# Whole steps on VectorE in the last group of a scan, half of the updates on TensorE

**Profile.** How to read it: one execution, slowest core, us unless ns; L and a number is a source line. 1 busy time by engine, 2 the same in 40 slices (tenths; PEclk the granted TensorE clock), 3 DMA queues, 4 the chain that set the end, 5 groups by cost and what they waited for, 6 DMA issues and landing times.

```text
span 2117.3 us, 38711 instructions
## 1 busy us (share of the span) xinstructions
PE 1928.0 (91%) x14628; PEld 1295.9 (61%) x14628; DVE 1671.2 (79%) x2915; ACT 1112.3 (53%) x2456; POOL 558.4 (26%) x494
## 2 busy tenths in 40 slices
PE   7888788889999999999999999999999977788897
PEld 5788678766666666666666666666666643222222
DVE  3465566589888888988888888888988886688885
ACT  3334433356556666666665556666666654333331
POOL 0121212123333223223333333223223222212121
PEclk9999989999999999999999999999999998899998
DMA  7011111157776667766667766677666678454541
GB/s 284 21 56 37 32 31 44 48 156 205 196 193 185 185 193 204 192 190 191 195 190 200 200 189 184 182 192 208 192 192 190 184 205 219 144 171 144 163 147 62
DMA packets 129321, 338.67 MB, mean 160 GB/s; under 512 B 27488, under 2 KB 28512, under 8 KB 128240
## 3 DMA queue, kind: packets, MB, share of 16 engines
q1 hardware_dynamic: 129136, 336.20, 55.8%
HBM read 301.80 MB, written 34.34 MB: 159 GB/s over the span
## 4 chain that ended last, share of the span: by engine, by line
PE 60%; DVE 20%; ACT 9%; issue 7%; DMA 2%; SPq 0%; POOL 0%; DVEq 0%; ACTq 0%; POOLq 0%
PE pi L963 18%; PE pa L1150 10%; PE pa L963 10%; DVE ring L723 6%; PE py L1062 5%; PE pa L970 5%; DVE xc L831 4%; DVE ring L750 3%; ACT prob L561 3%; ACT xc L580 2%; PE ps L956 2%; DMA xb<-xn_d 2%; PE pi L1138 2%; PE ps L1011 2%; PE ps L988 2%
## 5 line engine op out<-in xcount | busy, mean ns | idle before, releaser
L723 DVE CUSTOM_DVE_ANT_0 ring<-ring,xb,top 128x1024 f32<-128x1024 f32 x384 | 543.4, 1415 | 8.4 <-ACT xb L524 6.8
L524 ACT ACTIVATE xb<-xb,bq 128x1024 f32<-128x1024 f32 x384 | 437.2, 1145 | 86.4 <-DMA xb<-xn_d 85.3
L1062 PE MATMUL py<-ring,c_bd 128*32 128x512 f32 x2048 | 261.4, 618 | 30.5 <-DVE ring L723 29.7
L430 POOL TENSOR_TENSOR prob<-prob,rinv 128x512 f32<-128x512 f32 x128 | 134.1, 1051 | 582.0 <-DVE rinv L793 582.0
L963 PE MATMUL pi<-xn_t,w 128*128 128x128 f32 x2048 | 255.4, 286 | 27.5 <-DVE xn_t L778 24.3
L963 PEld LDWEIGHTS pi<-xn_t,w 128*128 128x128 f32 x2048 | 249.9, 202 | 42.8 <-DVE xn_t L778 28.0
L831 DVE SCALAR_TENSOR_TENSOR xc<-xr,cvec,xc 128x128 f32<-128x128 f32 x768 | 257.6, 401 | 0.4 <-ACT xc L580 0.3
L1150 PE MATMUL pa<-w_out,z_t 128*128 128x512 f32 x512 | 243.5, 614 | 0.7 <-ACT z_t L536 0.7
L561 ACT ACTIVATE prob<-ps,nmax 128x128 f32<-128x128 f32 x512 | 177.7, 357 | 2.6 <-DVE nmax L787 2.6
L1150 PEld LDWEIGHTS pa<-w_out,z_t 128*128 128x128 f32 x512 | 92.2, 192 | 124.7 <-issue 123.6
L1062 PEld LDWEIGHTS py<-ring,c_bd 128*32 128x32 f32 x2048 | 51.2, 110 | 166.0 <-issue 134.1
(11 more groups left out here) (149 smaller groups left out, 3151.8 us busy)
## 6 DMA issues: line engine op xcount, KB each, us to landing
xb<-xn_d SPq DMA_DIRECT2D x384, 512.0 KB, 4.7
xb<-xn_d SPq DMA_DIRECT2D x128, 256.0 KB, 3.6
xn_d<-xn_tok SPq DMA_DIRECT2D x128, 128.0 KB
zb<-xn_d SPq DMA_DIRECT2D x32, 512.0 KB, 5.0
x_tok<-in_x SPq DMA_DIRECT2D x32, 256.0 KB, 2.7
s_res<-in_cond SPq DMA_DIRECT2D x32, 256.0 KB, 3.4
s_res<-in_x_t SPq DMA_DIRECT2D x32, 256.0 KB, 6.7
x_d<-thg SPq DMA_DIRECT2D x128, 64.0 KB
```

Source lines behind the costliest of these rows:

```text
L430: nc.gpsimd.tensor_tensor(prob[:, j], prob[:, j], rinv[:, 4 * j:4 * j + 4, None].to_broadcast([P, 4, T]), ALU.mult).then_inc(s_pr, 1)
L524: nc.scalar.activation(xb[buf][:], xb[buf][:], ACT.Copy, scale=bq[e % 2][:, s:s + 1]).then_inc(s_u, 1)
L723: nc.vector._custom_dve(bass.dve_ops.TENSOR_ADD_SAT, out=ring[:, entry(j, s), :], in0=ring[:, entry(j, s - 1), :], in1=xb[step % XBUF][:], ...
L1062: last = nc.tensor.matmul(py[32 * col:32 * col + 32, H * half:H * half + H], c_bd[j % 2][:, s, :], ring[:, entry(j, s), H * half:H * half ...
```

**Timings so far.**

| what | value |
|---|---|
| median of 3 runs | 2118.57 us (2117.47 to 2127.03) |
| the profiled execution | 2119.27 us |
| its span | 2117.3 us |
| PE busy | 1928.0 us (91%) |
| DVE busy | 1671.2 us (79%) |
| ACT busy | 1112.3 us (53%) |
| POOL busy | 558.4 us (26%) |
| chain that ended last | PE 60%, DVE 20%, ACT 9%, issue 7%, DMA 2% |

**Reference program.**

```python
Bm, Cm, dt = jnp.split(xn @ W_xproj.T, 3, axis=-1)
dt = jnp.tanh(dt @ W_dt.T + b_dt) * 0.01
Ad = 1.0 + dt * A                                  # A = -tanh(A_log), 16 states
Bd = Bm * jnp.minimum(jnp.linalg.norm(xn, axis=-1, keepdims=True), 1.0)
def step(h, inputs):                               # h: [sequence, 16, 1024]
    ad, bd, xt, ct = inputs
    h = jnp.clip(h * ad[:, :, None] + bd[:, :, None] * xt[:, None, :], -10.0, 10.0)
    yt = jnp.einsum('bd,bdh->bh', ct, h)
    return (h, yt)
y = ys + D * xn
return y * jax.nn.silu(gate) @ W_out.T
```

**Change tried.** In the last group VectorE does whole steps of 1024 columns again. In each four steps the first two take their update from PSUM: four matmuls (two steps by two halves) write four adjoining banks, now one tile `ps` of 2048 columns, of which a step reads 1024. The other two take it from loaded rows, scaled by ScalarE, as in the earlier groups. Loads are therefore numbered apart from steps (`rows_of`, `load_of`). The block of x for the matmuls holds both halves of two of each four steps. B's coefficients, their block-diagonal form and its turning come three slots earlier, and the first updates of a block are made at the end of the block before it.

```diff
+        def rows_of(load):
+            k = load - BT * LAST
+            return load if k < 0 else BT * LAST + 4 * (k // 2) + 2 + k % 2
+        def load_of(step):
+            k = step - BT * LAST
+            return step if k < 0 else BT * LAST + 2 * (k // 4) + k % 4 - 2
...
             def one(i, s):
                 step = BT * (i - L_SCAN) + s + AHEAD
-                if 0 <= step < BT * LAST:
+                if 0 <= step < BT * LAST + 2:
                     x_rows(step)
-                if step == BT * LAST:
-                    sp.wait_ge(s_xst, 64 * NB)
-                    for k in range(XBUF):
-                        half_x_rows(step + k)
-                if BT * LAST <= step < BT * NJ - XBUF:
-                    half_x_rows(step + XBUF)
+                if BT * LAST + 2 <= step < BT * NJ and step % 4 == 2:
+                    for load in (load_of(step), load_of(step + 1)):
+                        if load + 2 < BT * LAST + 8 * GB:
+                            x_rows(load + 2)
...
-                    if step == BT * LAST - 1:
-                        for k in range(3):
-                            half_update(BT * LAST + k)
-                    if BT * LAST <= step < BT * NJ - 3:
-                        half_update(step + 3)
+                    if BT * LAST <= step < BT * NJ and s % 2 == 0:
+                        update(step + 1 if s % 4 == 0 else step)
+                    if i >= TAIL and s == 14 and active(i, L_DER):
+                        turned_b(i - L_DER)
...
-                dve.wait_ge(s_u, step + 1)
+                if j >= LAST and s % 4 < 2:
+                    dve.wait_ge(s_up, 4 * ((step - BT * LAST) // 4) + 2 * (s % 4) + 2)
+                    u = ps[:, CI * (s % 4):CI * (s % 4) + CI]
+                else:
+                    dve.wait_ge(s_u, load_of(step) + 1)
+                    u = xb[load_of(step) % XBUF][:]
                 dve.wait_ge(s_h, step)
                 nc.vector._custom_dve(bass.dve_ops.TENSOR_ADD_SAT, out=ring[:, entry(j, s), :], in0=ring[:, entry(j, s - 1), :],
-                                      in1=xb[step % XBUF][:], s0=top[par][:, s:s + 1], s1=low[par][:, s:s + 1]).then_inc(s_h, 1)
-            def half_scan(s, j):
...
+                                      in1=u, s0=top[par][:, s:s + 1], s1=low[par][:, s:s + 1]).then_inc(s_h, 1)
             def derived(s, e):
-                if s == 13:
+                if s == (10 if e > LAST else 13):
...
-                at = (6, 9) if j >= LAST else (8, 10)
+                at = (5, 9) if j >= LAST else (8, 10)
...
+            def two_updates(j, q):
+                if q == 0:
+                    pe.wait_ge(*emptied("bT", j))
+                    pe.wait_ge(s_xp[j % 2], 32 * ((j - LAST) // 2 + 1))
...
+                if j > LAST or q:
+                    pe.wait_ge(s_h, BT * j + 4 * q - 2)
+                for k in range(4):
+                    h = slice(32 * k, 32 * k + 32)
+                    nc.tensor.matmul(bank[f"ps{k}"], b_t[j % 2][h, q, :], x_pair[j % 2][h, :], start=True, stop=True).then_inc(s_up, 1)
...
             def tail(s, i):
-                if s % 4 == 0 and scanned:
-                    half_update(j, s // 4)
-                if s == 0 and o >= LAST:
-                    half_quad(o, QUADS - 1, 1)
-                elif s == 0:
+                if s == 0:
                     quad(o, QUADS - 1)
-                elif s % 4 == 0 and scanned:
-                    half_quad(j, s // 4 - 1, 1)
+                if s in (4, 8, 12) and scanned:
+                    quad(j, s // 4 - 1)
...
-                if s % 4 == 2 and scanned:
-                    half_quad(j, s // 4, 0)
+                if s in (2, 6, 10) and scanned:
+                    two_updates(j, (s + 2) // 4)
...
+                if s == 13 and active(i, L_DER):
+                    turn_b(i - L_DER)
                 if s in (9, 11, 13, 15):
                     out_part(o, s // 2 - 4)
                 if s == 15 and active(i, L_DER):
-                    turn_b(i - L_DER)
+                    two_updates(j + 1, 0)
```

More of the change, by code:

```diff
@@ L165, in build @@
         b_t = [prob[:, 1 + i] for i in range(2)]
-        x_half = [flat_of(prob_t[:, i]) for i in range(2)]
-        xh = [xb[i % XBUF][:, H * (i // XBUF):H * (i // XBUF) + H] for i in range(2 * XBUF)]
+        x_pair = [flat_of(prob_t[:, i]) for i in range(2)]
         gate = sb("gate", [P, CI])
@@ L175, in build @@
         py = ctx.enter_context(nc.psum_tensor("py", [P, CI], f32))
-        bank = {name: ctx.enter_context(nc.psum_tensor(name, [P, 512], f32)) for name in BANKS}
+        ps = ctx.enter_context(nc.psum_tensor("ps", [P, 2048], f32))
+        bank = {name: ctx.enter_context(nc.psum_tensor(name, [P, 512], f32))[:] for name in ("pa", "pi")}
+        bank.update({f"ps{i}": ps[:, 512 * i:512 * i + 512] for i in range(4)})
         def flat(ap):
@@ L252, in build @@
         s_xb = [sem(f"x_rows_loaded_{i}") for i in range(XBUF)]
-        s_xh = [sem(f"half_x_rows_loaded_{i}") for i in range(2 * XBUF)]
-        s_xhalf = [sem(f"half_x_block_loaded_{i}") for i in range(2)]
+        s_xp = [sem(f"x_of_two_steps_loaded_{i}") for i in range(2)]
         s_bbd = sem("b_blockdiag_ready")
-        s_h0 = sem("step_done_in_first_half")
-        s_y0 = sem("y_quad_of_first_half_in_psum")
-        s_up = sem("half_update_in_psum")
+        s_up = sem("update_in_psum")
         s_u = sem("update_ready")
@@ L305, in _, with x_rows @@
             sp.dma_start(w_out[:], a["w_out"]).then_inc(s_wout, 16)
-            def x_rows(step):
+            def x_rows(load):
+                step = rows_of(load)
                 g, t = divmod(step, T)
-                buf = step % XBUF
-                if t == 0:
+                buf = load % XBUF
+                if t == 0 or load == BT * LAST:
                     sp.wait_ge(s_xst, 64 * GB * (g + 1))
-                sp.wait_ge(s_h, max(step - XBUF + 1, 0))
-                if step < XBUF:
+                sp.wait_ge(s_h, rows_of(load - XBUF) + 1 if load >= XBUF else 0)
+                if load < XBUF:
                     sp.wait_ge(s_table, 1)
@@ L345, in one @@
                         sp.wait_ge(s_up, BT * (e - LAST - 1))
-                    sp.dma_start(x_half[e % 2], xn_d[e // GB, e % GB].rearrange("q r b c -> (q r b) c")[:, H:CI]).then_inc(s_xhalf[e % 2], 16)
+                    for q in range(2):
+                        sp.dma_start(x_pair[e % 2][64 * q:64 * q + 64, :],
+                                     xn_d[e // GB, e % GB, q].rearrange("r b (h c) -> h (r b) c", h=2)).then_inc(s_xp[e % 2], 16)
                 if active(i, L_LN) and i and s == 0:
@@ L388, in one @@
                     g, k = divmod(e, GB)
-                    if s == 11:
+                    if s == (6 if e > LAST else 11):
                         if k == 0:
@@ L448, in derived @@
             def derived(s, e):
[L449 to L455, removed]
+                if s == (11 if e > LAST else 14):
                     pool.wait_ge(s_der, e + 1)
@@ L462, in derived @@
                             pool.wait_ge(*filled("bT", e - 1))
-                        blocks(b_bd.rearrange("p m t -> p (m t)").rearrange("p (s c) -> p s c", c=32), bq[e % 2][:]).then_inc(s_bbd, 1)
+                        for half in range(2):
+                            nc.gpsimd.tensor_tensor(
+                                b_bd.rearrange("p r (q h m) -> p r q h m", q=2, h=2)[:, :, :, half, :],
+                                bq[e % 2][:].rearrange("p (r q) -> p r q", q=4)[:, :, 0:2, None].to_broadcast([P, 4, 2, 32]),
+                                mask[:, :, None, :].to_broadcast([P, 4, 2, 32]), ALU.mult).then_inc(s_bbd, 1)
                     if e >= 2:
                         pool.wait_ge(s_y, QUADS * (e - 1))
-                    blocks(c_bd[e % 2][:], cq[e % 2][:]).then_inc(s_cbd, 1)
+                    nc.gpsimd.tensor_tensor(
+                        c_bd[e % 2][:].rearrange("p (r q) m -> p r q m", q=4),
+                        cq[e % 2][:].rearrange("p (r q) -> p r q", q=4)[:, :, :, None].to_broadcast([P, 4, 4, 32]),
+                        mask[:, :, None, :].to_broadcast([P, 4, 4, 32]), ALU.mult).then_inc(s_cbd, 1)
             def scanned(s, j):
@@ L518, in update @@
             def update(step):
-                buf = step % XBUF
+                load = load_of(step)
+                buf = load % XBUF
                 e, s = divmod(step, BT)
-                if s == 0:
+                if s == (2 if e >= LAST else 0):
                     act.wait_ge(s_der, e + 1)
-                act.wait_ge(s_xb[buf], 16 * (step // XBUF + 1))
+                act.wait_ge(s_xb[buf], 16 * (load // XBUF + 1))
                 nc.scalar.activation(xb[buf][:], xb[buf][:], ACT.Copy, scale=bq[e % 2][:, s:s + 1]).then_inc(s_u, 1)
[L526 to L532, removed]
             def kept(name, n, dst, src):
@@ L541, in v_copy, with turned_b @@
                 kept("v", n, v_tok[:], bank["pa"][:])
```

(33 more changed lines are left out.)

**Forecast.** TensorE was to become the limit at 31.3 us per block, saving 37 us over eight blocks; with perhaps 5 us at the entry, about 42 us less some for an in-order wait gave 2080 us, 8 times in 10 between 2064 and 2100.

**After the run.** Change in run time: -1.6%.

The changed kernel takes 2084.84 us (median of 4 runs, 2080.71 to 2087.91) beside 2118.02 us before (4 runs). The ratio is 0.9835, 95% interval 0.9809 to 0.9861.

What follows compares the result with a forecast made beforehand.

Steps and rivals of the forecast that it cites:

- VectorE's time: Last group: sixteen whole steps take 24.2 us against 31.4 us for half steps, PSUM reads costing no more than SBUF reads.
- The block: Sixteen steps of the last group take 31.3 us, 4.6 us less per block, 37 us over eight.
- The term for the clock: In a last-group block, about 1 us (an estimate) of TensorE's 31.6 us came from slow passes and goes.
- TensorE becomes the limit: In the last group's blocks VectorE needs about 28 us, so TensorE's 31.6 us, its matmuls unchanged in number, sets the length.
- Loads should stay hidden: Last group's loads stay the same in bytes and are issued about eight steps ahead, so they should cost no time.
- The new in-order wait: An unnamed wait, given no size, takes some off the total gain of about 42 us.
- The entry: At the last group's start, the second half step's 8.60 us wait behind ScalarE's scaling goes, worth perhaps 5 us.
- The way to a slower kernel: Last group's whole steps all stretch like one of 2.02 us: 38.5 us per block, 2139 us in all; slower 0.05.

**Why the prediction was right in size and only in part about the limit.**

The forecast was 2080 us, 8 times in 10 between 2064 and 2100 us, and 2084.84 us was measured, 33.2 us less than before. The main cause of the gain is that whole steps free VectorE, in an order of slots that hands the other engines their inputs in time; it takes both. Half steps in the old order take 2120.2 us, half steps in the new order 2111.3 us, whole steps in the old order 2144.2 us, and both together 2084.8 us (the last in another set of runs, beside 2118.0 us). Alone, the new order is worth 0.4% and whole steps cost 1.1%; together they give 1.65%. The new order for half steps did without one part, the first updates at the end of the block before.

**VectorE's time.** The forecast set sixteen whole steps, one block, at 24.2 us against 31.4 us for the half steps, with reading PSUM as cheap as reading loaded rows. That held: but for one step in a block, a whole step took 1.34 us from either. With half steps in the new order VectorE's busy time and its gaps of 0.17 us between dependent steps made 34.7 of a block's 34.79 us, so nothing else could shorten it. With whole steps it is busy for 25.7 us, and with these gaps 27.2 of 30.91 us. With each whole step issued as two instructions of 512 columns, and all else as in the changed kernel, the block took 32.91 us and the kernel 2095.2 us, so the width of the instruction is worth about 10 of the 33 us. What makes up the 16 us between those 2095.2 us and the 2111.3 us of half steps in the new order was not taken apart; gaps between dependent instructions add 3.85 us to a block of the latter and 1.6 us to one of the former, and loads and first updates differ as well.

**The block.** It was forecast at 31.3 us, 4.6 us less than before, and measured at 30.91 us on average, 4.7 us less; eight blocks gave 32.9 + 4.3 = 37.2 us where 37 us were forecast. That the sum came out so well is partly luck. It took 31.6 us of work for TensorE, less 1 us that came from passes at a low clock, plus about 0.7 us of waiting. TensorE was busy for 29.0 us of a block and waited 1.9 us: 1.0 us for the load of the residual x_o, 0.8 us for ScalarE's copy of it and 0.1 us for the gate. The work was set 1.6 us too high and the waiting 1.2 us too low. The term for the clock was about right: before, six of seven blocks ran at a granted clock of 0.95 and took about 1.5 us longer than the one at 1.00 (34.27 us), after the change one of seven did. By these blocks the clock is worth about 1.1 us of the 4.7 us (an estimate).

**"TensorE becomes the limit."** This step is right for part of a block. TensorE is busy for 48.63 of 50 us after the change, 44.06 us before. In a block of 30.36 us at the full clock the first 8.3 us go by VectorE's steps up to the gate, for which TensorE waits 0.60 us; then TensorE works for 21.0 us without a gap, and the last two steps wait 0.49 us for updates that come near the end of that row of work. With four of its eight output-projection matmuls left out per block, 3.8 us less work, and the residual loaded earlier, the three blocks at a granted clock of 0.99 to 1.00 took 28.90 to 29.93 us, 0.4 to 1.5 us less than any block with the full projection. So at the full clock TensorE's work counts, but not alone: in the block of 28.90 us TensorE waited 0.71 us for the gate, 0.36 us for a step and 1.50 us ahead of the last updates, while VectorE was still in its steps. The other four blocks took 31.3 to 33.0 us, since TensorE waited 2.6 to 2.8 us for ScalarE's copy and its next passes took 3.4 to 3.75 us in place of 1.95 us, at a granted clock of 0.90 to 0.95 for the block and 0.50 to 0.56 in those passes (1.2 GHz for most of their time). The kernel therefore took 2077.6 us, the same as with the early load and the full projection (2078.2 us), and the averages of the block, 30.92 and 30.94 us, agree by accident. With the projection cut and the residual late six of seven blocks ran at 0.90, and the kernel took 2088.1 us. What the forecast lacked is the time in which TensorE waits for the load, the copy and the gate, 1.9 us of a block where it allowed about 0.7 us. What sets the length of the blocks that are longer than 30.36 us is only read from the rows: late loads of x and of the residual, and ScalarE's copies that stand behind them in its order. No run moved the loads of x.

**"Loads should stay hidden."** This failed in part. The bytes per block are the same, but the block is shorter, and loads of 512 KB replaced those of 256 KB: the DMA share rose from 0.46 to 0.76 in the same 50 us, the residual landed 10.8 us after issue in place of 3.9 us, and ScalarE waited 5.2 us per block for its rows. In the changed kernel that cost TensorE 1.0 us per block. Issued six slots earlier, in a block as long, the residual landed after 4.8 us, so its place among the other loads counts as well as their amount.

**The new in-order wait.** The forecast took off something for one without naming it, and treated the order of slots as a detail. The order is half of the matter: with whole steps in the old order the coefficients' load was issued too late, VectorE idled 5.5 us for it, TensorE 5.4 us for the block-diagonal B that follows, and the block took 39.90 us. Which of the moves (gate, coefficients and B, first updates) is needed was not tried one by one.

**The entry.** Worth 5 us in the forecast, the entry to the last group gave 3.3 us, from the last addition of D times x ahead of the group to the first one in it (50.76 to 47.42 us). The long wait of VectorE inside it did go, 8.60 us to 1.89 us; against it, the last steps before the group came later. There the queue that issues loads stood 9.1 us for the store of the raw coefficients to land, where it stood 2.3 us before.

**The way to a slower kernel** that the forecast named was that all steps stretch to the 2.02 us seen once. It is real, but rare: in a block, one of sixteen steps took 2.04 us, the one that ran beside GpSimd's product with the gate. That product took 2274 ns on average in the blocks, 1282 ns before. Steps that read their update from PSUM stayed at 1.34 us. The Trainium skill, on the page "SBUF — State Buffer", section "Who interferes with whom", says that a VectorE instruction with two inputs in SBUF contends with a GpSimd instruction that reads SBUF, and that one with at most one such input does not (outside the two-port modes). The trace agrees with that rule in these two kinds of steps: 2.04 us for a step with state and rows in SBUF, 1.34 us for one with its update in PSUM beside the second half of the product. Not each step of the first kind is stretched: the one at 1911.04 us, begun 0.16 us before the product, took 1.34 us.

**What to carry to other kernels.**

Merging dependent instructions of a recurrence saves their fixed gaps as well as their time, but only once every input that the faster engine will ask for is issued earlier; move the loads and the small preparations in the same change, and count in steps of the faster engine how far ahead they are. A busy share near one does not prove that an engine is the limit: take some of its work away and see whether the block shrinks, block by block and with the granted clock beside each, since an average can hide a shorter block behind a slower clock. On an engine with work of several stages in fixed order, a copy that stands behind a late load is as late as the load.

**What the runs showed of the hardware that was not expected.**

- Two VectorE half steps that don't depend on each other start 0.72 us apart, dependent ones that wait for the earlier one's semaphore 0.98 us, though each lasts 0.81 us. One step as two independent halves took 1.69 us from start to start, as one instruction 1.51 us.
- After some waits TensorE's passes ran at half pace: with half of the projection left out, four passes took 3.75 us after a wait of 0.78 us that followed one of 2.60 us, at a granted clock of 0.50 (1.2 GHz), against 1.95 us at 1.00. Not after each: with the residual loaded earlier as well, they took 1.95 us after a wait of 3.04 us in one block and 3.75 us after one of 2.84 us in another.
- With the same number of bytes per block in loads of twice the size, in a block shorter by 13%, other loads landed nearly three times as late (4.6 to 13.2 us for zb, 3.9 to 10.8 us for the residual). The residual issued six slots earlier landed after 4.8 us.
